# Expert tiles' W1 fetched from HBM per tile, and gathered rows in twelve slots

## The diff under test

The resident `w1_sb` and its load are gone. SyncE loads the tile's expert number from the table and starts a transfer of 256 KB from HBM into one of four slots of `w1_tile`; it does so for tiles 0 and 1 ahead of the pipeline and then at step 4, after the row fetch of that step. DVE's copy and its register load are gone, and TensorE waits for the transfer's semaphore. The slots of rows (`got`) and results (`done`) are twelve instead of six, and with them the part that is written out and the body of the loop are twice as long.

```diff
-    UT = 6
+    UT = 12
+    W1_SLOTS = 4
...
-        w1_sb = sb("w1_sb", [P, E * HID])
...
-        w1_tile = sb("w1_tile", [P, 2, HID])
+        w1_tile = sb("w1_tile", [P, W1_SLOTS, HID])
...
+        w1_in = [sem(f"w1_in{h}") for h in range(W1_SLOTS)]
...
-            sp.dma_start(w1_sb[:, :], w1).then_inc(S["ffn_in"], 16)
             sp.dma_start(w2_sb[:, :], w2).then_inc(S["ffn_in"], 16)
 
             sp.wait_ge(S["table_done"], 1)
+
+            def load_w1(t):
+                expert = sp.value_load(tile_expert[0:1, bass.ds(t.n, 1)], min_val=0, max_val=E - 1)
+                if t.least >= W1_SLOTS:
+                    sp.wait_ge(S["hid_in_ps"], t.n - W1_SLOTS + 1)
+                sp.dma_start(w1_tile[:, t.slot(W1_SLOTS), :], w1[:, bass.ds(expert * HID, HID)])\
+                  .then_inc(w1_in[t.slot(W1_SLOTS)], 16)
+
+            load_w1(Item(UT, 0, 0))
+            load_w1(Item(UT, 0, 1))
             for h in range(UB):
                 sp.wait_ge(rows_free[h], 16 * (1 + TB * (NB // UB)))
 
             def step(at):
-                t = at(0)
+                t, t4 = at(0), at(4)
                 if t is not None:
                     row = sp.value_load(tile_row[0:1, bass.ds(t.n, 1)], min_val=0, max_val=E * REGION - P)
...
+                if t4 is not None and t4.least >= 2:
+                    load_w1(t4)
             pass_2(sp, step)
...
-            pe.wait_ge(S["ffn_in"], 32)
+            pe.wait_ge(S["ffn_in"], 16)
...
-                    pe.wait_ge(S["w1_tile_done"], t4.n + 1)
+                    pe.wait_ge(w1_in[t4.slot(W1_SLOTS)], 16 * (UT // W1_SLOTS * t4.j + t4.c // W1_SLOTS + 1))
                     for c in range(CH):
-                        mm = t_.matmul(hid_ps[h][:, c, :], w1_tile[:, h, P * c:P * c + P], got_T[:, h, :],
+                        mm = t_.matmul(hid_ps[h][:, c, :], w1_tile[:, t4.slot(W1_SLOTS), P * c:P * c + P], got_T[:, h, :],
                                        start=True, stop=True)
...
-            dve.wait_ge(S["ffn_in"], 32)
-
-            def load_w1(t):
-
-                expert = dve.value_load(tile_expert[0:1, bass.ds(t.n, 1)], min_val=0, max_val=E - 1)
-                if t.least >= 2:
-                    dve.wait_ge(S["hid_in_ps"], t.n - 1)
-                v.tensor_copy(w1_tile[:, t.slot(2), :], w1_sb[:, bass.ds(expert * HID, HID)])\
-                 .then_inc(S["w1_tile_done"], 1)
-
-            load_w1(Item(UT, 0, 0))
-            load_w1(Item(UT, 0, 1))
 
             def step(at):
                 t2, t3, t5 = at(2), at(3), at(5)
-                if t3 is not None and t3.least >= 2:
-                    load_w1(t3)
```

More of the change, by code:

```diff
@@ L225, in build @@
             "seen_done", "pos_done", "counts_in_ps", "table_step", "table_done",
-            "got_n_done", "got_in_ps", "got_T_done", "w1_tile_done", "hid_in_ps", "hid_done",
+            "got_n_done", "got_in_ps", "got_T_done", "hid_in_ps", "hid_done",
             "y_in_ps", "done_ready", "passed_gate")}
```

## What the kernel has to compute

```python
x = L0_attn_H                                        # [16, 256, 128]
x = x + _L0_attn_ref(_layernorm(x), W_qkv, b_qkv, W_proj, b_proj, gamma, beta)
x = x + _L0_ffn_ref(_layernorm(x), Wr, W1, W2)

# _L0_ffn_ref
logits = flat @ Wr                                   # [4096, 8]
top_vals, top_idx = jax.lax.top_k(logits, 2)
w_top1 = jax.nn.softmax(top_vals, axis=-1)[:, 0]
top1 = top_idx[:, 0]
h = jax.nn.gelu(jnp.einsum('td,edh->teh', flat, W1), approximate=False)
y = jnp.einsum('teh,ehd->ted', h, W2)
y_sel = jnp.take_along_axis(y, top1[:, None, None], axis=1)[:, 0, :]
out = w_top1[:, None] * y_sel
```

## Baseline

| | before |
|---|---|
| median of 3 executions | 219.66 us (218.51 to 220.61) |
| span of the profiled execution (its own time was not recorded) | 217.1 us |
| TensorE, matmul, busy | 179.9 us, 83% |
| VectorE (DVE) busy | 146.2 us, 67% |
| ScalarE busy | 103.6 us, 48% |
| GpSimd busy | 119.3 us, 55% |
| fetch of W1 and of W2 at the start (two transfers) | 2048 KB each, 17.4 us to landing |
| fetch of one tile's rows | 66 KB, 1.8 us to landing |
| HBM | 9.46 MB read, 5.26 MB written |

### Its profile

One profiled execution on the slowest core, in us unless ns is written; L12 is line 12 of the kernel. 1 busy time (PEld: TensorE's weight loads), 2 busy tenths in 40 slices (PEclk: granted clock), 3 DMA queues, 4 the chain that ended last, 5 costly groups with the idle time before them and its releaser, 6 DMA issues.

```text
span 217.1 us, 5165 instructions
## 1 busy us (share of the span) xinstructions
PE 179.9 (83%) x1264; PEld 150.0 (69%) x1266; DVE 146.2 (67%) x653; ACT 103.6 (48%) x312; POOL 119.3 (55%) x170
## 2 busy tenths in 40 slices
PE   6575999998999979895670549999999999999930
PEld 2353787776867767684530239999989999999920
DVE  3889789999999999897647514555545555555410
ACT  2355787777777767662210025443434444444310
POOL 4453574387877778787667501544535445545550
PEclk9889999999999999999675588999999999999985
DMA  4999100000000000000101121222222222212000
GB/s 115 361 425 414 43 5 0 2 29 25 25 26 25 25 12 25 28 26 25 37 14 40 50 49 38 74 64 60 70 61 54 65 65 62 73 55 67 27 2 0
DMA packets 9759, 14.47 MB, mean 67 GB/s; under 512 B 2233, under 2 KB 7995, under 8 KB 9358
## 3 DMA queue, kind: packets, MB, share of 16 engines
q1 hardware_dynamic: 6912, 9.20, 13.0%
q0 software_dynamic: 2464, 4.81, 6.6%
q10 hardware_dynamic: 366, 0.26, 0.4%
HBM read 9.46 MB, written 5.26 MB: 68 GB/s over the span
## 4 chain that ended last, share of the span: by engine, by line
PE 48%; DVE 19%; issue 10%; POOL 8%; DMA 6%; ACT 2%; SPq 1%; POOLq 1%; DVEq 1%
PE bank L598 16%; PE bank L609 16%; POOL moments L408 4%; PE bank L551 3%; POOL expert_rows L379 3%; PE bank L591 3%; DMA expert_rows<-rows,pos 3%; DMA x_sb<-x 2%; PE bank L487 2%; DVE stat L753 2%; DVE attn L800 2%; DVE rows L861 2%; PE bank L504 2%; DVE regrouped L812 2%; DVE gate_den L918 1%
## 5 line engine op out<-in xcount | busy, mean ns | idle before, releaser
L441 POOL DMA_INDIRECT out<-done,done_token x39 | 38.5, 988 | 49.1 <-DVE done L1002 46.7
L609 PE MATMUL bank<-w_sb,hid 128*128 x312 | 42.8, 280 | 0.0
L598 PE MATMUL bank<-got_T,w_tile 128*128 128x128 f32 x312 | 42.6, 281 | 0.0
L379 POOL DMA_INDIRECT expert_rows<-rows,pos x32 | 32.7, 1022 | 15.3 <-issue 10.8
L598 PEld LDWEIGHTS bank<-got_T,w_tile 128*128 128x128 f32 x312 | 39.1, 197 | 0.2
L609 PEld LDWEIGHTS bank<-w_sb,hid 128*128 128x128 f32 x312 | 37.9, 191 | 1.0 <-issue 0.2
L408 POOL TENSOR_TENSOR moments<-moments,neg_half 128x6 f32<-128x6 f32 (+2 forms) x21 | 23.8, 1131 | 25.4 <-DVE moments L794 25.3
L675 ACT ACTIVATE hid<-bank 128x512 f32<-128x512 f32 x39 | 23.3, 598 | 24.9 <-PE bank L598 24.8
L976 DVE COPY w_tile<-w_sb 128x512 f32 x39 | 16.7, 428 | 20.2 <-issue 12.4
L679 ACT COPY got_T<-bank 128x128 f32<-128x128 f32 x39 | 10.3, 265 | 30.8 <-PE bank L591 30.8
L487 PE MATMUL bank<-wqkv,xnT 128*128 128x256 f32 x64 | 19.2, 396 | 0.0
(11 more groups left out here) (138 smaller groups left out, 355.9 us busy)
## 6 DMA issues: line engine op xcount, KB each, us to landing
w_sb<-w SPq DMA_DIRECT2D x2, 2048.0 KB, 17.4
got<-expert_rows SPq DMA_DIRECT2D x39, 66.0 KB, 1.8
x_sb<-x SPq DMA_DIRECT2D x1, 1536.0 KB, 9.5
out<-done,done_token POOLq DMA_INDIRECT x39, 2.3
expert_rows<-pad_rows POOLq DMA_DIRECT2D x4, 132.0 KB, 6.7
expert_rows<-rows,pos POOLq DMA_INDIRECT x32, 2.4
x_sb<-x SPq DMA_DIRECT2D x2, 128.0 KB, 4.5
x_sb<-x SPq DMA_DIRECT2D x1, 256.0 KB, 6.0
```

The lines of the kernel that those rows point to most:

```text
L379: g.indirect_dma_start(out=rows_dram, in_=rows[:, (b.c - (not last)) % UB, tile, :], out_offset=bass.IndirectOffsetOnAxis(ap=pos[:, (b.c / ...
L441: g.indirect_dma_start(out=out, out_offset=bass.IndirectOffsetOnAxis(ap=done_token[:, t.slot(UT):t.slot(UT) + 1], axis=0), in_=done[:, t.s ...
L598: mm = t_.matmul(hid_ps[h][:, c, :], w1_tile[:, h, P * c:P * c + P], got_T[:, h, :], start=True, stop=True)
L609: mm = t_.matmul(y_ps[h], hid[:, h, c, :], w2_sb[:, bass.ds(expert * HID + P * c, P)], start=c == 0, stop=c == CH - 1)
```

## Forecast, written ahead of the run

It took TensorE to bound the second pass before and SyncE after, at about 2.25 us per tile against 1.89; the last W1 landing at 212.2 us moved the end by 7 us, 219.7 + 7 = 226.7; predicted 226 us, range 218.5 to 233.

## Measured

Slower: a run takes 7.0% more time than it did.

The changed kernel takes 233.91 us (median of 4, 232.7 to 234.25) against 219.08 us (median of 4) for the kernel before: ratio 1.070, 95% interval 1.064 to 1.076, so 7% or 15 us slower. The medians are of all executions, while a ratio and its interval are of the fast ones alone (within 1.5% of the kernel's fastest), and can differ by some tenths of a per cent from the quotient of two medians. It was forecast slower, at 226 us with 233 us as the upper end; the loss is twice the one forecast. The profiled execution took 234.25 us with a span of 232.5 us, 15.4 us more than the span of before.

The account below looks back on a forecast made before the run.

Parts of the forecast that it names:

- SyncE's pair: Second pass: row fetch 1.1 us plus W1's fetch, together about 2.25 us per tile, more than TensorE's 1.89 us.
- the four slots: Second pass: no help, since tile 2's W1 is issued only after seven row fetches, at 133.1 us.
- The first W1 issue of the pass: Tile 2's W1, issued seven row fetches of 1.1 us after 125.4 us, at 133.1 us.
- The rival it named: SyncE's pair under 1.9 us, TensorE keeps pace, about 217.5 us; no own chance (faster by over 1% 0.09, within 1% 0.15).
- the freed DVE copies: Second pass: 39 copies of 427 ns removed, alone at most 2 to 3 us; in the total, nothing subtracted.
- the sum: Tile 34's W1 issued at 205.1 us, the last by 209.7, landed 212.2; end 7 us later, 219.7 + 7 = 226.7 us.
- the start of the pass: Second pass's first row fetch left at about 125.4 us, as in the kernel before, with no delay added.
- the last four tiles: End of second pass: W1 issues without row fetches between, 4 x 1.15 us after 205.1 us, so by 209.7 us.
- the end of the sum: Last tile's W1 lands at 212.2 us, where its first product began at about 205.1 us before; 7 us later.
- The pace over 32 tiles: Second pass, tile 2 to tile 34: W1 issues 2.25 us apart, from 133.1 to 205.1 us.
- A landing: Second pass: a W1 transfer estimated to land in 2.5 us, taken from 66 KB needing 1.9 us.

## Looking back

### Why the prediction had the direction and mechanism right and the size wrong

**The main cause.** SyncE runs two fetches per tile one after the other, each a register load from the table (0.27 us), register arithmetic (0.15 us), 0.33 us of issue and short steps between, 1.09 us in all. A pair takes 2.18 us where TensorE needs 1.89 us, and SyncE became the pace setter. With only the register load and the offset of W1's fetch taken away, and every byte kept, the kernel took 219.95 us, the time of the kernel before; with a quarter of the bytes and all instructions kept it still took 231.39 us. So it is SyncE's instructions, not the traffic or the latency of W1. They account for the longer pass (88.7 us from first to last product instead of 76.8); the other 3.4 us come before its first product.

**What held.** The prediction said that SyncE's pair would take about 2.25 us and outlast TensorE's tile, and that the four slots wouldn't help because tile 2's W1 is issued only after seven row fetches. The first W1 issue of the pass came 7.6 us after the first row fetch (7.7 forecast), and over 32 tiles SyncE took 2.29 us each (73.3 us from 136.59 to 209.92), the bare pair of 2.18 plus stops of some 0.35 us now and then.

**The rival it named** was that SyncE overlaps register load and issue and does the pair in under 1.9 us. It does not: one fetch is 1.09 us wherever SyncE runs unhindered. With the pair brought to 1.56 us by leaving out W1's register load and offset, TensorE did keep the pace, as the rival had it, but the time was 219.95 us and not its 217.5 us, with a pass that began later (first product at 132.2 us, 129.2 us in the kernel before). That the freed DVE copies are worth nothing, as the sum had it, no run tested alone.

Two terms of the sum failed: it put the delay at the start of the pass at nothing (3.5 us), and it let the last four tiles follow SyncE's issues instead of TensorE's pace (2.9 us).

**The failed step: the end of the sum.** The prediction let the end follow the landing of the last tile's W1: the last four are issued 1.15 us apart, so it had the last product start at 212.2 us. The spacing of the issues was right (tile 34 at 209.9 us, tile 38 at 214.65 us), but TensorE can't take four tiles at 1.15 us. Tile 34's product started at 213.03 us, as its W1 had landed, and the last four at TensorE's own pace: tile 38's at 220.5 us, 2.9 us after its W1 had landed. When the slow supplier speeds up, the consumer's pace takes over; the step should have been 4 x 1.89 us after tile 34. The timeline of the kernel after shows the change of pace setter (start us, us):

```profile
208.80 0.33 SPq L323 DMA_DIRECT2D got<-expert_rows  x1
...
209.92 5.06 SPq L308 DMA_DIRECT2D w_tile<-w  x5
...
210.88 1.13 PE L610 MATMUL bank<-got_T,w_tile 128*128 128x128 f32 x8
...
213.03 1.06 PE L610 MATMUL bank<-got_T,w_tile 128*128 128x128 f32 x8
...
214.92 1.06 PE L610 MATMUL bank<-got_T,w_tile 128*128 128x128 f32 x8
...
220.50 1.06 PE L610 MATMUL bank<-got_T,w_tile 128*128 128x128 f32 x8
```

After the last row fetch at 208.80 us only W1 fetches are left, five issues in 5.06 us, while TensorE's products go on 1.89 us apart.

**The missing term: the start of the pass.** The prediction left the first row fetch at 125.4 us. It came at 128.96 us, 3.5 us later. Of these, 2.3 us are a later table (started at 123.3 instead of 121.0 us), a shift of the first pass. It built up at several places, one of them (0.7 us) a place where the kernel before was faster than every other kernel, and its cause stays open: with W1's load at the start put back the table came at 121.5 us, but the times didn't show this beyond their spread (232.09 against 233.91 us). The other 1.2 us are the last scatter, which landed later beside the first two W1 transfers: with a quarter of their bytes the first row fetch again came 4.5 us after the table, as before, and not 5.7 us. The chain of the kernel after has the last scatter at 3.85 us:

```profile
124.30 3.85 DMA expert_rows<-rows,pos
```

The kernel before has it in its chain of waits:

```profile
122.05 2.36 DMA expert_rows<-rows,pos
```

**Smaller terms.** The pace over 32 tiles was 2.29 instead of 2.25 us, 1.3 us more. A landing took 3.0 instead of the 2.5 us estimated, 0.5 us more, again paid once.

All together, against the forecast first product of the last tile at 212.2 us: 3.5 (start) + 1.3 (pace) + 0.5 (landing) + 2.9 (last four) + 0.1 = 8.3 us, which gives the measured 220.5 us. The forecast had the loss at 7 us; with these terms it is 15.3 us.

**The half of the change that gained.** The prediction had no term for the twelve slots. They alone brought the kernel from 219.05 to 217.15 us, with products 73.8 instead of 76.8 us from first to last. Why isn't known. That the changed kernel can hardly show this gain, since TensorE waits for W1 there, is argued and wasn't run.

On the issuing engine the Trainium skill says, in "DMA: Bandwidth & Descriptors", section "Issuing engines are not separate DMA queues", that starting DMAs from several engines saves only the sequencer's time, "which is usually small relative to the DMA itself". The numbers agree for one transfer: 0.33 us of issue, or 1.09 us with its register load and arithmetic, against a landing of 3.0 us. For a stream of them the landings overlap and the sequencer's times add up, and there 2.18 us per tile against 1.89 decided.

### What to carry to other kernels

Cost a per-tile DMA by its issuer's whole instruction sequence, register loads and address arithmetic included, and compare the sum per tile with the bound engine's tile; here bytes and landing mattered only after that. Slots hide latency, not a supplier that is slower than its consumer. At the end of a pass ask again which engine sets the pace, and at its start what else is in flight that the first transfers will delay.

### What the runs showed of the hardware

- A fetch whose address comes from a table in SBUF costs SyncE 1.09 us: 0.27 us of register load, 0.15 us of register arithmetic, 0.33 us of issue, the rest short steps between. Leaving out the load and the offset brought a pair of fetches from 2.18 to 1.56 us.
- W1's 256 KB landed in 3.0 us (median), at 173 GB/s in the pass, and in 3.3 us at 211 GB/s; 64 KB in 1.8 us at 88 GB/s.
- Two transfers of 256 KB beside the last indirect writes raised the landing of the last of these from 2.36 to 3.85 us; beside two of 64 KB it was 2.60 us.
- Between 10 and 20 us TensorE's granted clock differed much from profile to profile (0.89, 0.87, 0.66, 0.66, 0.59, 0.57 over six kernels whose work there is the same but for W1's load), and didn't go with the end of the first pass. Later it fell in every profile, but not at the same time: at 102 to 104 us it was 0.50 in one and 1.00 in the five others.
